# Value weights of a mixture-of-experts loop: loads issued from ScalarE's queue instead of SyncE's

### What is the reference?

```python
e_idx = token_ids.reshape(N).astype(jnp.int32) * HASH_PRIME % E
...
slot = jnp.where(keep, e_idx * C + pos, E * C)
buf = jnp.zeros((E * C + 1, D), dtype=x.dtype).at[slot].set(xk_flat)
expert_in = buf[:E * C].reshape(E, C, D)
h = jnp.square(jax.nn.relu(jnp.einsum('ecd,edf->ecf', expert_in, w_key)))
expert_out = jnp.einsum('ecf,efd->ecd', h, w_value)
...
return r * y
```

### Which lines change?

The wait for the value product and the load of the next value weights leave SyncE's loop. ScalarE, which waits for the same product before it copies the result out, issues the load right behind that wait and ahead of the copy. The next items' keys and x stay on SyncE's queue, and the first two items' weights are loaded by SyncE ahead of the loop as before.

```diff
-                def load_val(item, s):
-                    sp.dma_start(val[s][:], dram["w_value"][bass.ds(item % E, 1)].rearrange("e p a b -> (e p) a b")).then_inc(val_in[s], 16)
...
-                def next_val(before, s):
-                    sp.wait_ge(val_ps, before + 3)
-                    load_val(before + 2, s)
...
                 with sp.Fori(0, less) as i:
                     next_key(2 * i + 1, 1)
-                    next_val(2 * i, 0)
                     next_key(2 * i + 2, 0)
-                    next_val(2 * i + 1, 1)
                 next_key(less * 2 + 1, 1)
-                next_val(less * 2, 0)
-                next_val(less * 2 + 1, 1)
...
-                def store(item, s, before):
+                def store(item, s, before, more=False):
+
                     act.wait_ge(val_ps, item + 3)
+                    if more:
+                        act.dma_start(val[s][:], dram["w_value"][bass.ds((item + 2) % E, 1)].rearrange("e p a b -> (e p) a b")).then_inc(val_in[s], 16)
                     act.wait_ge(y_out[s], before)
...
                     relu(2 * i + 1, 1)
-                    store(2 * i, 0, 64 * i + 64)
+                    store(2 * i, 0, 64 * i + 64, more=True)
                     relu(2 * i + 2, 0)
-                    store(2 * i + 1, 1, 64 * i + 64)
+                    store(2 * i + 1, 1, 64 * i + 64, more=True)
```

### What does the profiler show before the change?

The page is one execution under the profiler, slowest core; times in us unless marked ns, Lnnn a source line. Parts: engine busy times, 40 slices in busy tenths (PEclk is TensorE's granted clock), DMA queues, the critical chain, the costliest instruction groups (busy, mean ns, idle before and its releaser), DMA issues. The chain is left out here.

```text
span 10325.4 us, 674747 instructions
## 1 busy us (share of the span) xinstructions
PE 9761.2 (95%) x306889; PEld 8386.8 (81%) x306895; DVE 5856.7 (57%) x30429; ACT 3395.6 (33%) x18203; POOL 346.6 (3%) x999
## 2 busy tenths in 40 slices
PE   6888789999999889999999889999999889999999
PEld 4555589999999789999999779999999767777777
DVE  3444346666666446666666446666666435555555
ACT  2333223333333223333333223333333212222222
POOL 0000000000000000000000000000000000000000
PEclk9999999999999999999999999999999989999999
DMA  2101350000000350000000440000000440000000
GB/s 95 37 29 37 131 219 5 5 5 5 5 5 5 146 196 5 5 5 5 5 5 5 161 181 5 5 5 5 5 5 5 180 166 10 8 8 8 8 8 11
DMA packets 107473, 448.97 MB, mean 43 GB/s; under 512 B 14962, under 2 KB 64114, under 8 KB 79827
## 3 DMA queue, kind: packets, MB, share of 16 engines
q1 hardware_dynamic: 70994, 379.08, 9.4%
q10 hardware_dynamic: 28672, 12.60, 0.4%
q0 software_dynamic: 5120, 16.78, 0.4%
HBM read 360.11 MB, written 48.30 MB: 40 GB/s over the span
## 5 line engine op out<-in xcount | busy, mean ns | idle before, releaser
L181 PE MATMUL bank<-weights,h_gru 128*2 128x128 f32 x131072 | 4104.2, 273 | 36.9 <-DVE h_gru L835 17.4
L181 PEld LDWEIGHTS bank<-weights,h_gru 128*2 128x2 f32 x131072 | 3387.9, 106 | 614.0 <-DVE h_gru L835 409.1
L181 PE MATMUL bank<-weights,h_leaky 128*2 128x128 f32 (+1 forms) x65536 | 2342.6, 273 | 199.5 <-ACT h_leaky L712 181.7
L181 PE MATMUL bank<-weights,rh_run 128*2 128x128 f32 (+1 forms) x65536 | 2311.1, 273 | 6.3 <-issue 4.2
L181 PEld LDWEIGHTS bank<-weights,h_leaky 128*2 128x2 f32 (+1 forms) x65536 | 1863.8, 97 | 543.2 <-ACT h_leaky L712 468.3
L181 PEld LDWEIGHTS bank<-weights,rh_run 128*2 128x2 f32 (+1 forms) x65536 | 1793.5, 97 | 158.2 <-DVE rh_run L814 72.2
L811 DVE STREAM_TRANSPOSE r_t_run<-bank 128x32 f32<-128x32 f32 (+1 forms) x4096 | 781.0, 229 | 848.5 <-PE bank L181 827.8
L696 ACT ACTIVATE cand_and_keep_run<-h_t_run 128x2 f32<-128x2 f32 (+1 forms) x4096 | 772.4, 208 | 1332.3 <-DVE h_t_run L832 1332.3
L685 ACT ACTIVATE gate_r_run<-r_t_run 128x2 f32<-128x2 f32 (+1 forms) x4096 | 762.2, 206 | 1071.1 <-DVE r_t_run L811 1049.4
L832 DVE STREAM_TRANSPOSE h_t_run<-bank 128x32 f32<-128x32 f32 (+1 forms) x4096 | 781.2, 229 | 481.6 <-PE bank L181 425.4
L688 ACT ACTIVATE zero_and_z_run<-z_t_run 128x2 f32<-128x2 f32 (+1 forms) x4096 | 628.2, 200 | 1283.0 <-DVE z_t_run L816 1283.0
(11 more groups left out here) (159 smaller groups left out, 4541.7 us busy)
## 6 DMA issues: line engine op xcount, KB each, us to landing
weights<-in_w_key SPq DMA_DIRECT2D x64, 2048.0 KB, 11.9
weights<-in_w_value SPq DMA_DIRECT2D x64, 2048.0 KB, 13.2
ada_w_run<-in_w SPq DMA_DIRECT2D x16, 1024.0 KB
xin_run<-expert_in SPq DMA_DIRECT2D x256, 48.0 KB, 10.2
expert_out<-yo_run ACTq DMA_DIRECT2D x256, 48.0 KB, 6.8
weights<-in_wg SPq DMA_DIRECT2D x12, 1024.0 KB, 16.2
weights<-in_ug SPq DMA_DIRECT2D x12, 1024.0 KB, 22.0
expert_in<-zeros_run SPq DMA_DIRECT2D x16, 576.0 KB
```

What stands on the lines that cost most here:

```text
L181: last = pe.matmul(bank[32 * j:32 * j + m, 0:P], states[:, q - chunks.start, :], w[:, q, j * P:(j + 1) * P], start=False, stop=(q == KC - ...
```

### How fast was the old version?

| what | value |
|---|---|
| median of 3 runs | 10327.94 us (10316.53 to 10334.97) |
| profiled execution, its time / its span | 10327.11 us / 10325.4 us |
| TensorE busy | 9761.2 us (95% of the span) |
| VectorE, ScalarE busy | 5856.7 us (57%), 3395.6 us (33%) |
| key weight loads, SyncE's queue | 64 of 2048 KB, 11.9 us from issue to landing |
| value weight loads, SyncE's queue | 64 of 2048 KB, 13.2 us |
| x loads, SyncE's queue | 256 of 48 KB, 10.2 us |
| result stores, ScalarE's queue | 256 of 48 KB, 6.8 us |

### Did it help?

Run time stayed within half a per cent, up by 0.17%.

The changed kernel takes 10344.19 us (median of 20 runs, 10329.12 to 10363.01) against 10327.75 us for the kernel before (20 runs, 10309.97 to 10342.39): 16.4 us more, a ratio of 1.0017 with a 95% interval of 1.001 to 1.0023. The change makes the kernel a little slower, and the difference is clear of noise.

A forecast was written before the change was run, and what follows sets the result against it. The prediction took TensorE and the DMA engines, both full in the experts' stages, as the bound. It set a few us of a possible 18 us gain against a possible 20 us loss and forecast no measurable change: 10,325 us, range 10,306 to 10,345.

The forecast's parts named there:

- a few us of gain: TensorE's wait for turned x in the four expert stages: a few us expected of 18 us at most.
- the 0.2% called "same": Whole kernel's time within 0.2% of the kernel before: chance 0.86; faster by more 0.06, slower by more 0.08.
- No new queue can move more bytes, since TensorE and the DMA engines are both full.: Experts' stages: TensorE busy 25.00 of 25 us, DMA share 1.03 at 423 GB/s, so TensorE has almost nothing to win.
- The value load doesn't start earlier, and ScalarE's 0.4 us more don't count.: Issue at 1285.07 us already; ScalarE's copy and next relu slip some 0.4 us, but nothing on TensorE's path waits.
- A little earlier x is paid by a little later values, which have about 15.5 us from issue to use.: Load queues: keys and x share engines with the value load instead of standing behind it; same bytes in the same period.
- TensorE's wait for x, beyond the stage starts, is about 18 us and could at most be won.: Third stage waits 10.8 us, about 6.3 us its start; remaining 4.5 us in each of four stages is 18 us at most.
- The strongest way to the other side: less efficient transfers or late values, 20 us.: Interleaving two 2 MB streams costs 3% on about 170 us of loading in each of four stages: about 10,348 us.

The follow-up runs named there:

- e3_scalar_issue_alone: Kernel before, plus one 2 KB transfer issued by ScalarE on its own queue, behind the value product wait and ahead of the copy: 10270.45 us, ratio 1.0014.
- e4_scalar_work_alone: Kernel before, plus one 128x384 copy within SBUF on ScalarE where the change issues the value load, no transfer added or moved: 10322.4 us, ratio 1.0003.

### Why was the prediction wrong?

The prediction was no measurable change, 10,325 us, with a few us of gain. The kernel became 16.4 us slower (ratio 1.0017, interval 1.001 to 1.0023). That is inside the 0.2% called "same" and at the upper edge of the range, but the sign is the other one.

The main cause: x lands later, and x was the load with the least time to spare. SyncE issues an item's keys and behind them its x. With the values on the same queue, x landed a median of 1.6 us behind its keys (items from the sixth of a stage on). With the values on ScalarE's queue it lands 5.7 us behind them, while small packets of x go one for one with packets of the value load: 61 packets, 0.03 MB, beside 60 of values, 0.98 MB, in 2.5 us. TensorE's wait for x turned by VectorE grew from 37.7 us in 25 waits to 53.2 us in 47, that is by 15.5 us, and the four expert stages from 757.0 to 771.7 us (771.7 again when the change was run a second time). A stage's last keys landed 167.2 us after its first key product, 167.5 before, but its last x 172.9 instead of 169.1 (means of the four stages). With the x loads issued ahead of the keys, and the values still on ScalarE's queue, the stages took 749.3 us, and the ratio to the kernel before fell from 1.0019 (1.001 to 1.0028, the change's second run) to 0.9996 (0.9987 to 1.0005). With x ahead of the keys and the values left on SyncE's queue the stages took 748.3 us: with x first, moving the values costs the stages 1.0 us, with x last 14.7.

In those 2.5 us both queues moved on together, with 61 packets beside 60, and from 1324.5 to 1327 us again with 60 (0.03 MB) beside 61 (1.00 MB). So x paid here by the number of its small rows, 384 of 512 bytes an item beside value packets of 16 KB, and not by its bytes.

Point by point:

- *No new queue can move more bytes, since TensorE and the DMA engines are both full.* Right: over 100 us of each stage 402 to 406 GB/s after and 408 to 416 before. But "both full" hid that the DMA is the slower of the two. Where TensorE waits for nothing, an item takes 10.5 us (keys at 3624.74 and 3635.27 us before); where it waits for x, 11.4 us before (3669.27 and 3680.68) and 11.35 us after (3626.06 and 3637.41). Every item of a stage costs some of the time that the loads have to spare, and TensorE's 25.00 us in 25 only showed that it wasn't used up yet. The final pace is the same in both kernels (medians of 11.41 and 11.34 us an item); the change makes a stage reach it at the sixth or seventh item instead of at the tenth to fifteenth.
- *The value load doesn't start earlier, and ScalarE's 0.4 us more don't count.* Right in effect: a kernel with 0.52 us of work put in the same place, without a transfer, stayed at 1.0003 (0.9994 to 1.0012).
- *A little earlier x is paid by a little later values, which have about 15.5 us from issue to use.* This is the step that failed, and by its sign. In effect it let the two queues share the DMA engines by bytes, so that x would profit from no longer standing behind a value load. Measured, the values came sooner (10.0 us to landing instead of 13.2) and x later relative to its keys. Spare time was moved from the load that had none to lose to the ones that then kept it unused: from the sixth item of a stage on, keys landed a median of 6.5 us and values 6.6 us ahead of their product (2.5 and 2.3 before).
- *TensorE's wait for x, beyond the stage starts, is about 18 us and could at most be won.* The size was close: 37.7 us less the four starts of about 6 us is some 14 us. But it was treated as a gain with a floor; the same wait could double, and it did, to about 29 us.
- *The strongest way to the other side: less efficient transfers or late values, 20 us.* The size was close to the 16.4 us measured, and that is mostly luck. The values were early, not late. The rate did fall, by 1.6% where 3% was guessed, but the items at which TensorE waits took no longer than before, so the lower rate was no price of its own that shows.

Not settled by a run: what part of the 14.7 us, if any, two weight streams have by moving fewer bytes per us (with x ahead of the keys 1.0% fewer on two queues than on one, and stages 1.0 us longer, within the scatter of single stages); and what part the stores have, which stood behind the values (8.7 us to landing instead of 6.8). With x ahead of the keys and the values on ScalarE's queue the stores took 13.0 us to landing, and the kernel was no slower than before.

### What carries over to other kernels?

When a load is moved to another queue, ask of each load that stays: what has the least time to spare, how many packets is it, and whose packets will it now take turns with? Here x, in 384 rows of 512 bytes, landed a median of 1.6 us behind its keys when it trailed them with all weights on one queue, 5.7 us behind them when it trailed them while the other queue held value packets of 16 KB, and 5.6 us ahead of them when it was issued first, with the values still on ScalarE's queue. That last order took the loss away (ratio 0.9996 instead of 1.0019), and is the one to try where a small transfer in many packets trails large ones. Full engines at both ends of a buffer (TensorE busy for 25.00 of 25 us at a DMA share of 1.03) didn't show who was ahead: landing times that creep up from item to item did (from 8.3 us at the fourth item to 14.6 us at the twelfth, for the keys of the second stage before), and TensorE's wait for x came there at the eleventh.

### What did the runs show of the hardware?

- **One small transfer more** (e3_scalar_issue_alone): ScalarE's queue passed 36736 packets instead of 28672, 144 more for each of 56 transfers of 2 KB: 128 of 16 bytes and 16 of 4 bytes. The DMA engines moved 408, 399, 401 and 395 GB/s over 100 us of the four stages instead of 416, 408, 408 and 410, at a share of 1.02 to 1.03 in both. An item at which TensorE waits for x took a median of 11.8 us instead of 11.4, and the ratio is 1.0014 (1.0005 to 1.0023). The packets of 16 bytes took a median of 9 ns each, 0.07 us an item over 16 engines; why an item became 0.4 us longer was not tried.
- **Work in the same place and no transfer** (e4_scalar_work_alone): 0.52 us more on ScalarE for each of 56 items. An item at which TensorE waits for x took a median of 11.4 us, as in the kernel before, and the ratio is 1.0003 (0.9994 to 1.0012).

So the transfer that was meant to probe ScalarE alone went with a slower pace of the DMA engines, and the work without a transfer did not.
